# Splat profiles from one exponent table and a ratio per axis, with three products moved to GpSimd ahead of the scale

**Profiler page.** One profiled execution on the slowest core, in us unless ns is written; L12 is line 12 of the kernel. 1 busy time (PEld: TensorE's weight loads), 2 busy tenths in 40 slices (PEclk: granted clock), 3 DMA queues, 4 the chain that ended last, 5 costly groups with the idle time before them and its releaser, 6 DMA issues.

```text
span 237.8 us, 3442 instructions
## 1 busy us (share of the span) xinstructions
PE 200.6 (84%) x1329; PEld 127.2 (54%) x1329; DVE 185.5 (78%) x233; ACT 120.2 (51%) x230; POOL 123.7 (52%) x82
## 2 busy tenths in 40 slices
PE   0105888889999999999899989899639999999991
PEld 0004667568888988878444544344314445544450
DVE  1787978997299849999699997599969999028084
ACT  2436997521977649032799635722165425332231
POOL 0758999932900081000059964689980699951000
PEclk9999999999999999999999999999967999999998
DMA  7999600000024260000000899996329662296917
GB/s 192 225 237 214 129 3 0 0 3 11 4 86 126 45 154 3 0 3 0 0 1 3 176 182 214 192 212 149 82 47 223 157 123 50 52 236 155 224 32 199
DMA packets 12037, 24.62 MB, mean 104 GB/s; under 512 B 5603, under 2 KB 6645, under 8 KB 10997
## 3 DMA queue, kind: packets, MB, share of 16 engines
q1 hardware_dynamic: 8756, 19.48, 36.9%
q10 hardware_dynamic: 3264, 4.93, 9.1%
HBM read 6.11 MB, written 4.72 MB: 46 GB/s over the span
## 4 chain that ended last, share of the span: by engine, by line
PE 40%; POOL 18%; issue 16%; DVE 12%; DMA 5%; ACT 5%; SPq 2%; DVEq 0%; ACTq 0%; POOLq 0%
PE psum L1000 23%; PE psum L931 13%; DVE psum L1162 9%; POOL kt L538 7%; DMA x_sb<-in_x_dram 4%; PE psum L896 3%; POOL r_sb L373 2%; POOL r_sb L374 2%; DMA ht<-hp 2%; POOL hp L381 2%; POOL hp L382 2%; SPq L427 1%; ACT kt L759 1%; POOL xh_t L565 1%; DVE small L1038 1%
## 5 line engine op out<-in xcount | busy, mean ns | idle before, releaser
L1000 PE MATMUL psum<-xt_u,cv_t 128*128 128x480 f16 (+1 forms) x540 | 107.4, 362 | 9.0 <-ACT kt L759 7.1
L1000 PEld LDWEIGHTS psum<-xt_u,cv_t 128*128 128x128 f16 x540 | 53.2, 99 | 62.6 <-issue 12.8
L931 PE MATMUL psum<-kt,xt_u 128*128 128x280 f16 (+14 forms) x648 | 76.2, 274 | 3.3 <-POOL kt L538 3.2
L1162 DVE SCALAR_TENSOR_TENSOR psum<-xh_t,dwc,psum 128x768 f32<-128x768 f32 (+1 forms) x36 | 64.7, 1821 | 6.8 <-ACT psum L731 6.1
L931 PEld LDWEIGHTS psum<-kt,xt_u 128*128 128x128 f16 x648 | 58.8, 99 | 18.5 <-POOL kt L538 3.6
L759 ACT ACTIVATE kt<-psum,small 128x10 f32<-128x10 f32 (+7 forms) x84 | 30.1, 447 | 37.9 <-PE psum L1000 37.9
L691 ACT ACTIVATE r_sb<-psum,small 128x480 f32<-128x480 f32 (+1 forms) x20 | 12.0, 636 | 27.4 <-PE psum L931 27.4
L1162 DVE SCALAR_TENSOR_TENSOR acc<-xh_t,dwc,acc 128x768 f32<-128x768 f32 (+1 forms) x12 | 21.7, 1836 | 3.2 <-ACT acc L731 2.9
L373 POOL TENSOR_TENSOR r_sb<-x_sb 128x1152 f32<-128x1152 f32 x2 | 5.3, 2638 | 31.9 <-DVE x_sb L1083 31.9
L584 POOL TENSOR_TENSOR hp<-kt 128x1152 f32<-128x1152 f32 x3 | 9.0, 3015 | 14.3 <-DMA kt<-kt 14.3
L742 ACT ACTIVATE xt_u<-psum 128x768 f16<-128x768 f32 x9 | 7.3, 811 | 17.8 <-DVE psum L1162 17.6
(11 more groups left out here) (133 smaller groups left out, 211.4 us busy)
## 6 DMA issues: line engine op xcount, KB each, us to landing
ht<-hp SPq DMA_DIRECT2D x16, 288.0 KB, 5.5
kt<-kt ACTq DMA_DIRECT2D x12, 288.0 KB, 4.6
r_sb<-x_sb SPq DMA_DIRECT2D x12, 288.0 KB, 7.0
out_dram<-r_sb SPq DMA_DIRECT2D x12, 288.0 KB, 4.6
x_sb<-in_x_dram SPq DMA_DIRECT2D x4, 576.0 KB, 13.9
x_sb<-in_x_dram SPq DMA_DIRECT2D x4, 288.0 KB, 5.8
x_sb<-in_x_dram SPq DMA_DIRECT2D x4, 192.0 KB, 7.8
cvw<-in_L_conv_cv_w_dram SPq DMA_DIRECT2D x1, 576.0 KB, 16.7
```

The source lines that it names most:

```text
L931: last = pe.matmul(o[:, lo - r0:hi - r0, c0:c1], xt[:, xs, t % 2, n, :], src[:, lo - ROWS[a][0]:hi - ROWS[a][0], :], start=(first and (xs, ...
L1000: last = pe.matmul(o[:, h0 - r0:h1 - r0, c0:c1], cv_t[:, ws, t, :], u[:, b % 2, us, h0 + dr:h1 + dr, c0 + dc:c1 + dc], start=(t == TAP_ORD ...
L1162: return dve.scalar_tensor_tensor(rows, tap_in(b, t)[:, g0:g1], tap_w(t), rows, ALU.mult, ALU.add)
```

**Old kernel.**

| what | us |
|---|---|
| time, median of 3 | 239.66 (239.46 to 240.12) |
| the profiled execution's own time | 239.57 |
| its span | 237.8 |
| busy TensorE, VectorE, GpSimd, ScalarE | 200.6, 185.5, 123.7, 120.2 |
| four profile passes on GpSimd (L611 to L615) | 9.37 to 15.10 |
| variance known (L1055), then the power ends (L524) | 18.14, 18.79 |
| scale and bias end (L526), pixels normalised from | 19.37, 19.40 |
| first and last low half (L538) | 21.17, 49.77 |

**Computes.**

```python
kernel = jnp.exp(-0.5 * (xx2 / sx2 + yy2 / sy2)) / (2.0 * jnp.pi * jnp.sqrt(sx2 * sy2))
kernel = kernel / kernel.max(axis=(1, 2), keepdims=True)
kt = _grid_sample_translate(jnp.pad(kernel, ...), tx, ty)      # v0*(1-f) + v1*f on each axis
weighted = colors * opacity[None, :, :]
out = jnp.clip(jnp.einsum('bpc,phw->bchw', weighted, kt), 0.0, 1.0)
```

**Modification.** The table of exponents has a large negative value outside the kernel's reach, so that the exponential gives 0 there, and the two weight tables of each axis become one ratio f/(1-f) per pixel; the factor (1-f) of both axes goes into the opacity, which is applied as the product's scalar. GpSimd no longer makes the column profile (VectorE does, three instructions); it makes the two "spread" matrices, products 1 to 3 and the low halves 0 and 1, then the scale. The scale loses one step, since XS goes into the variance. The loaded constants shrink. The row exponents lie in SBUF, not PSUM. The orders of turns, evictions and splats are set anew.

```diff
-        FIRST_TURNS = {1: 3, 4: 4}
-        NEXT_TURNS = [{5: 0, 6: 1, 7: 2, 10: 3, 11: 4}, {12: 0, 13: 1, 14: 2, 16: 3, 17: 4},
+        FIRST_TURNS = {0: 2, 2: 3, 4: 4}
+        NEXT_TURNS = [{7: 0, 8: 1, 10: 2, 12: 3, 14: 4}, {12: 0, 13: 1, 14: 2, 16: 3, 17: 4},
                       {3: 0, 4: 1, 5: 2, 7: 3, 8: 4}, {}]
-        HI_AFTER = {0: [(0, 0)], 1: [(0, 1)], 2: [(0, 2)], 4: [(0, 3)], 6: [(0, 4)],
-                    11: [(1, 0)], 12: [(1, 1)], 13: [(1, 2)], 15: [(1, 3)], 16: [(1, 4)]}
-        LO_AFTER = {2: [(0, 0)], 3: [(0, 1)], 4: [(0, 2)], 6: [(0, 3)], 8: [(0, 4)],
-                    12: [(1, 0)], 13: [(1, 1)], 14: [(1, 2)], 16: [(1, 3)], 17: [(1, 4)]}
-        RIGHT_AFTER = 6
+        HI_AFTER = {5: [(0, 2)], 7: [(0, 3)], 8: [(0, 4)], 9: [(1, 0)], 10: [(1, 1)], 11: [(1, 2)],
+                    13: [(1, 3)], 15: [(1, 4)]}
+        LO_AFTER = {4: [(0, 0), (0, 1)], 6: [(0, 2)], 8: [(0, 3)], 10: [(0, 4)], 11: [(1, 0)], 12: [(1, 1)],
+                    13: [(1, 2)], 15: [(1, 3)], 17: [(1, 4)]}
+        RIGHT_AFTER = 7
...
-CONST_W = P + NA * (3 * NRW + 1) + NJ * (3 * NCW + 1) + 2
+TABLES = P + 3
+CONST_W = TABLES + NA * (NRW + 1) + NJ * (NCW + 1) + NA + NJ + CH
+POOL_PRODUCTS = 4
...
# GpSimd: the scale
-                link(pool.tensor_tensor(rstd, var, mhalf, ALU.pow))
-                pool.tensor_scalar(scale, rstd, XS, None, ALU.mult)
-                pool.tensor_scalar(bias, mean, rstd, -XS, ALU.mult, ALU.mult).then_inc(scale1, 1)
+                pool.tensor_tensor(scale, var, mhalf, ALU.pow).then_inc(scale1, 1)
                 pool.wait_ge(scale1, q + 1)
+                pool.tensor_scalar(bias, mean, scale, -1.0, ALU.mult, ALU.mult).then_inc(bias1, 1)
...
# GpSimd: its order up to the low halves
             pool.tensor_tensor(ex, by_col(argx, NCW + 1), each(iv[:, :, 1, :], NCW + 1), ALU.mult).then_inc(argx_done, 1)
-            pool.wait_ge(ex_done, 1)
-            link(pool.tensor_tensor(tx, ex[:, :, :, 0:NCW], by_col(wx0, NCW), ALU.mult))
-            link(pool.tensor_tensor(gx, ex[:, :, :, 1:NCW + 1], by_col(wx1, NCW), ALU.mult))
-            link(pool.tensor_tensor(gx, gx, tx, ALU.add))
-            pool.wait_ge(opn_done, 1)
-            pool.tensor_tensor(gx, gx, each(ov, NCW), ALU.mult).then_inc(gx_done, 1)
+            for b in range(PB):
+                own, other = (ident[:, 64 * b + 32 * n:64 * b + 32 * (n + 1)].unsqueeze(2).to_broadcast([P, 32, 4])
+                              for n in range(2))
+                pool.tensor_tensor(spread[:, P * b:P * (b + 1)].rearrange("p (c k) -> p c k", k=4), own, other,
+                                   ALU.add).then_inc(spread_done, 1)
+            pool.wait_ge(prod_rows, 1)
+            pool.wait_ge(gx_done, 1)
+            kernel(1)
+            kernel(2)
+            kernel_lo(0)
+            kernel(3)
+            kernel_lo(1)
             normalise(0)
-            for n in range(CH):
+            for n in range(2, CH):
                 kernel_lo(n)
...
# ScalarE: high halves 0 and 1 inside first_pixels, ahead of the square; then
-            for n in range(CH):
+            first_pixels()
+            kernel_hi(2)
+            kernel_hi(3)
+            normalise(0, 0)
+            pixels_hi(0, 0)
+            pixels_hi(0, 1)
+            for n in range(POOL_PRODUCTS, CH):
                 kernel_hi(n)
-                if n == 0:
-                    normalise(0, 0)
                 if n == RIGHT_AFTER:
                     normalise(0, 1)
                 for t, m in HI_AFTER.get(n, []):
...
# VectorE: the product, and the order up to the products
-                dve.tensor_tensor(dst, rows_of(j, a).unsqueeze(2).to_broadcast([P, nr, nc_]),
-                                  gx[:, j, a, 0:nc_].unsqueeze(1).to_broadcast([P, nr, nc_]),
-                                  ALU.mult).then_inc(prod_done, 1)
+                dve.scalar_tensor_tensor(dst, rows_of(j, a).unsqueeze(2).to_broadcast([P, nr, nc_]), ov[:, j, a:a + 1],
+                                         gx[:, j, a, 0:nc_].unsqueeze(1).to_broadcast([P, nr, nc_]),
+                                         ALU.mult, ALU.mult).then_inc(prod_done, 1)
...
+            for n in range(1, POOL_PRODUCTS):
+                a, j = n // NJ, n % NJ
+                ins = dve.tensor_scalar(pool_rows[:, n, 0:NR[a]], rows_of(j, a), ov[:, j, a:a + 1], None, ALU.mult)
+            ins.then_inc(prod_rows, 1)
+            dve.wait_ge(ex_done, 1)
+            for j in range(NJ):
+                ins = dve.scalar_tensor_tensor(gx[:, j], ex[:, j, :, 1:NCW + 1], ratio_x[:, j:j + 1],
+                                               ex[:, j, :, 0:NCW], ALU.mult, ALU.add)
+            ins.then_inc(gx_done, 1)
+            dve.wait_ge(gx_done, 1)
+            kernel(0)
...
-            dve.wait_ge(gx_done, 1)
-            for n in range(CH):
+            dve.wait_ge(scale1, 1)
+            out_, in_ = norm_tile(0, 0, 0, NORM)
+            dve.tensor_scalar(out_, in_, gn1[:, 3:4], gn1[:, 1:2], ALU.subtract, ALU.mult).then_inc(xh_dve, 1)
+            for n in range(POOL_PRODUCTS, CH):
                 kernel(n)
```

More of the change, by code:

```diff
@@ L65 @@
 KOFF = [sum(SIZES[:n]) for n in range(CH + 1)]
+NEVER = -1e34
 def profile_tables(blocks, width, start, pixel):
     first = (PATCH - K) // 2
-    arg = np.zeros((P, blocks, width + 1), np.float32)
-    w0 = np.zeros((P, blocks, width), np.float32)
-    w1 = np.zeros((P, blocks, width), np.float32)
+    arg = np.full((P, blocks, width + 1), NEVER, np.float32)
+    part = np.zeros((P, blocks), np.float64)
     for p in range(P):
         for k in range(blocks):
+            part[p, k] = shift(pixel(p, k)) - np.floor(shift(pixel(p, k)))
             for h in range(width + 1):
-                y = start[k] + h + shift(pixel(p, k))
-                n = int(np.floor(y)) - first
+                n = int(np.floor(start[k] + h + shift(pixel(p, k)))) - first
                 if 0 <= n < K:
                     arg[p, k, h] = -0.5 * (-5.0 + 10.0 * n / (K - 1)) ** 2
[L81 to L84, removed]
+    return arg.reshape(P, -1), part
 EDGE_HI, EDGE_LO = 0, 32
@@ L112, in constants @@
                 inverse[np.arange(C), s, dc, dr, np.arange(C)] = 0.5 * sign
+    argy, party = profile_tables(NA, NRW, [r[0] for r in ROWS], lambda p, a: RB * a + p // CB)
+    argx, partx = profile_tables(NJ, NCW, [c[0] for c in COLS], lambda p, j: CB * j + p % CB)
+    both = ((1 - partx)[:, :, None] * (1 - party)[:, None, :]).reshape(P, CH)
     parts = [np.eye(P, dtype=np.float32)]
-    parts += profile_tables(NA, NRW, [r[0] for r in ROWS], lambda p, a: RB * a + p // CB)
-    parts += profile_tables(NJ, NCW, [c[0] for c in COLS], lambda p, j: CB * j + p % CB)
-    parts += [(-2.0 / PIX * (k == 0)).astype(np.float32)[:, None], np.full((P, 1), -0.5, np.float32)]
+    parts += [(-2.0 / PIX * (k == 0))[:, None], np.full((P, 1), -0.5), np.full((P, 1), GN_EPS / XS ** 2)]
+    parts += [argy, argx, party / (1 - party), partx / (1 - partx), both]
     parts += [inverse.reshape(P, P), edge_table()]
-    return np.ascontiguousarray(np.concatenate(parts, axis=1))
-CONST_W = P + NA * (3 * NRW + 1) + NJ * (3 * NCW + 1) + 2
+    return np.ascontiguousarray(np.concatenate([t.astype(np.float32) for t in parts], axis=1))
+TABLES = P + 3
+CONST_W = TABLES + NA * (NRW + 1) + NJ * (NCW + 1) + NA + NJ + CH
+LATER = GR * PATCH + 2 * P + 1 + EDGE_W
+POOL_PRODUCTS = 4
 def splat_wavelet_kernel(nc, const, x, sigma_x, sigma_y, opacity, dw_w, dw_b, pw_w, pw_b, cv_w, cv_b, out):
@@ L134, in splat_wavelet_kernel @@
         x_sb = sb("x_sb", [P, PAIRS, H // 2 * W])
-        cst = sb("cst", [P, CONST_W])
+        cst = sb("cst", [P, TABLES + LATER])
+        pool_rows = sb("pool_rows", [P, POOL_PRODUCTS, NRW])
         kt = sb("kt", [P, 2, KOFF[-1]], F16)
@@ L182, in splat_wavelet_kernel @@
         ex = prof[:, EY:EY + EX].rearrange("p (j a w) -> p j a w", j=NJ, a=NA)
-        PT = EY + EX
-        ty = prof[:, PT:PT + CH * NRW].rearrange("p (j a h) -> p j a h", j=NJ, a=NA)
-        tx = prof[:, PT + CH * NRW:PT + CH * (NRW + NCW)].rearrange("p (j a w) -> p j a w", j=NJ, a=NA)
         gprof = r_sb[:, 1, :]
@@ L196, in splat_wavelet_kernel @@
         ident = cst[:, 0:P]
[L197 to L206, removed]
+        mean_ll, mhalf, eps_scaled = (cst[:, P + n:P + n + 1] for n in range(3))
+        at = TABLES
+        argy = cst[:, at:at + NA * (NRW + 1)].rearrange("p (a h) -> p a h", a=NA)
+        at += NA * (NRW + 1)
+        argx = cst[:, at:at + NJ * (NCW + 1)].rearrange("p (j w) -> p j w", j=NJ)
+        at += NJ * (NCW + 1)
+        ratio_y, ratio_x, both_parts = cst[:, at:at + NA], cst[:, at + NA:at + NA + NJ], cst[:, at + NA + NJ:CONST_W]
+        waste = cst[:, TABLES:TABLES + GR * PATCH]
+        AROW = TABLES + GR * PATCH
         arow, pws = cst[:, AROW:AROW + P], cst[:, AROW + P:AROW + 2 * P + 1]
         edge_in = cst[:, AROW + 2 * P + 1:AROW + 2 * P + 1 + EDGE_W]
-        assert AROW + 2 * P + 1 + EDGE_W <= at
```

(77 more changed lines are left out.)

**Estimate beforehand.** GpSimd, making the eighteen low halves, was taken to bound the first splat tile. About 3.4 us gained against about 5.5 us lost gave net about 2 us slower: 241.7 us, range 238.4 to 244.0.

**Effect.** Change in run time: +3.3%.

The changed kernel takes 248.11 us (median of 4 runs, 247.94 to 248.27) against 239.89 us for the kernel before, measured beside it: a ratio of 1.033, 95% interval 1.029 to 1.038. It is slower by about 8.2 us.

The account below looks back on a forecast made before the run.

Parts of the forecast that it names:

- The loop through ScalarE: First tile: GpSimd stands about 1.7, 1.1 and 1.7 us before high halves 12, 14, 16; with another 1 us, about 5.5 us lost.
- The further 1 us behind ScalarE's normalisation of the right half: First tile: another 1 us of GpSimd waiting called likely where ScalarE normalises the right half after high half 7.
- the forecast net of head start and loop: First tile: about 3.4 us gained against about 5.5 us lost, net about 2 us slower.
- the small step that the scale loses: Before the first tile's low halves: the scale drops one GpSimd step, a gain of about 0.5 us.
- nearly whole: End of the first splat tile: a shift of that stage's end should reach the kernel's end nearly whole.
- The head start: First tile: low halves 0 and 1 made in idle time, a shorter scale, perhaps earlier x; about 3.4 us gained.
- the half microsecond for the scale: Before the first tile's low halves: one GpSimd step dropped from the scale, about 0.5 us gained.
- the half for an earlier x: Start of the kernel: the smaller constant table may bring x some 0.5 us earlier.

**Why the prediction had the right sign and too small a size.**

The kernel became slower by 8.2 us (239.89 to 248.11 us), where about 2 us had been forecast, in a range up to 244.0 us. Two parts of the change carry the loss, and each was shown by taking it back: the later places of the second tile's transposes and evictions, which make GpSimd wait for ScalarE, and a subtract in GpSimd's normalising pass, which makes this pass two to three times as long and was not in the forecast at all. With the old places of the second tile's transposes and evictions, and the rest of the change kept, the kernel took 244.0 us; with GpSimd's normalising pass in its old form, and the rest kept, 244.4 us; with both, 238.7 us, slightly faster than the kernel before (ratio 0.9964, interval 0.9941 to 0.9987).

- **The loop through ScalarE: right.** GpSimd sets the pace of the first tile with eighteen low halves (the f16 remainders of the splat kernels), each of which needs the high half that ScalarE makes. The prediction said that ScalarE, in order, would stand for transposes that had been moved behind late splats, and so keep GpSimd waiting for high halves 12, 14 and 16: about 1.7, 1.1 and 1.7 us. The trace after shows waits of 1.80, 1.08 and 1.51 us there, all ended by ScalarE. The further 1 us behind ScalarE's normalisation of the right half did not occur in the changed kernel, where GpSimd came late; 0.70 us before low half 10 stood in its place. Sum 5.1 us, forecast 5.5. With GpSimd's pass back in its old form that wait did occur (1.32 us), the waits came to 5.7 us, and the first tile ended 2.2 us later than before: the forecast net of head start and loop.
- **The step that failed: GpSimd's normalising pass was left out of the sum.** The diff turns x*scale + bias into (x - mean)*scale on GpSimd, and the prediction counted only the small step that the scale loses. The pass over 768 elements per partition went from 1.38 to 2.94 us, that over 1152 from 1.36 to 4.29 us. The first delays the low halves of the first tile. The second is the main one: TensorE waits for its output at the first transposes of the third tile (1.90 us), and VectorE's later work is late by it too. Put into the kernel before by itself, this form took 244.8 us, 4.8 us more than that kernel. The subtract is the cause: (x + (-mean))*scale took 1.39 and 1.31 us in the same place, and the time of a single run was 239.6 us; x*scale - mean*scale took 3.35 and 4.28 us, and a single run 243.9 us. The pass is not the whole miss: with it in its old form the changed kernel still took 244.4 us.
- **Also not in the sum: what a long GpSimd pass does to VectorE.** A VectorE scaling of 128 x 128 values that took 0.28 us started at 65.60 us, 0.18 us into GpSimd's pass, and ended at 69.79 us, just behind the pass's end at 69.71. Two of VectorE's subband sums then ran beside GpSimd's subband sums and took 2.45 and 2.56 us (0.66 and 0.65 before, when GpSimd had been through with its own). So VectorE's low halves of the third tile's pixels came late, and TensorE waited 2.41 us more. The Trainium skill, "SBUF — State Buffer", section "Who interferes with whom", says that a VectorE instruction in a mode that uses both pairs of ports, as a `tensor_scalar` such as this scaling can be, contends with GpSimd for the pair that they share: whichever issues first holds it for its whole instruction, and the other blocks fully. The 4.19 us for 0.28 us of work agree with that, and so do 0.28 us where the scaling began 0.12 us ahead of a pass of 4.31 us (the subtract put into the kernel before). With the pass in its old form the scaling began 0.06 us behind the start of the pass and still took 0.28 us, so these traces do not show the rule without exception.
- **The second step that failed: that a shift of the first tile's end reaches the end of the kernel "nearly whole".** It grew. VectorE stands in the same loop (2.6, 2.4 and 2.1 us of waits for ScalarE's evictions), and its scaling of the depthwise weights took 1.40 us instead of 0.40, so it began the second pair's statistics at 52.37 us, 8.1 us later than before, while the first tile ended only 3.9 us later. With GpSimd's pass back in its old form, the first tile's 2.2 us became 4.4 us at the convolution's start: 1.4 us of slower splats behind the waits (granted clock 0.50, that is 1.2 GHz, from 50.9 to 53.0 us), and 0.8 us of waiting for VectorE at the third tile's fourth transposes.
- **The head start: nearly the forecast size, in part by luck, and mostly gone later.** With both parts taken back the last low half ended 1.9 us earlier than before, after a wait of 1.3 us at the right half's normalisation: 3.2 us of head start, forecast 3.4. But the half microsecond for the scale and the half for an earlier x did not appear: GpSimd's first normalising pass began at 19.44 us in that run and at 19.52 us in the changed kernel (19.47 before), and only with the pass alone put back at 19.05 us. In their place the pass itself was 0.4 us shorter (0.98 us), and the two low halves made ahead, with the gap between them, gave 2.8 us instead of 2.4. Of the lead of 1.9 us at the end of the first tile 0.9 us is left at the third tile's fourth transposes, where TensorE waits for VectorE.

The two causes overlap. Taking back either one saves 3.7 us (the subtract) or 4.1 us (the orders). Put back one at a time into the kernel with both taken back (238.7 us), they cost 5.7 us (orders) and 5.3 us (subtract), 11.0 us in sum, but 9.4 us together. Both make VectorE and TensorE late at the same two waits, and each alone brought a stretch of lower granted clock (0.50 and 0.56) that the changed kernel does not show at its waits; how the 1.6 us of overlap divide between these is not shown.

**What to carry to other kernels.**

Price every instruction that a diff rewrites, also where the arithmetic is the same: a subtract in place of an add on GpSimd tripled a pass (1.36 to 4.29 us) and cost about as much as the whole reordering. When work in program order is moved behind a later step, follow the loop (splat, transpose, eviction, high half, low half) around once and compare it with the work that the bound engine has meanwhile; here 3.4 us of loop against 1.6 us of work was a wait each time round. Then ask which other engine stands in the same loop, for its later work is late by its own waits, not by those of the bound engine: VectorE's statistics were 8.1 us late here, the first tile 3.9 us.

**What the runs showed of the hardware.**

- On GpSimd a two-operation pass with per-partition scalars took about 1.3 to 1.4 us over 128 x 1152 f32 with multiply and add in either order, and 4.3 us where one of the two operations was a subtract. A subtract of two tensors did not show this: in the kernel before GpSimd's add and its subtract for the column sums took 2.10 us each over 128 x 1152 f32. VectorE did not show it either: its own pass over 128 x 768 went through the same change from multiply and add to subtract and multiply, and took 0.68 us in both kernels. The Trainium skill, "GPSIMD Engine Reference", section "4.1 Engine selection", puts elementwise work with one input on GpSimd at roughly line rate. The add's 1.36 us, beside 1.34 us for ScalarE's normalising pass over 128 x 1152 in the same trace, fits that; the subtract's 4.29 us does not, and the measurement decides.
- Behind waits of TensorE some runs showed a second price, a lower granted clock. With the old places of the transposes and the subtract kept, the granted clock was 0.56 from 73.5 to 77.0 us (a mean of stretches at 1.2 and at 2.4 GHz), behind 70.0 to 73.5 us in which TensorE was busy for only 1.16 us. With the subtract alone in the kernel before it was 0.51 from 73.5 to 77.0 us, behind 1.45 us of work in the 3.5 us ahead. The changed kernel itself showed 1.00 around its first-tile waits (48 to 55 us), so this is no fixed cost of them.
